# Attention with group normalisation: the maxima run ahead of the scores by 12 slots instead of 14

## The chip, the cores and the metric

One Trainium2 chip, all 8 of its cores. Each core works on one image and they exchange nothing. The metric is the device time in microseconds of the slowest core; lower is better.

## What is computed

For each image x (384 channels, 1024 pixels), 32-group normalisation, attention with 8 heads of 48 channels over the 1024 pixels, a projection with bias, and the residual:

```python
def _L0_conv_ref(x, w_qkv, w_proj, b_proj):
    tokens = x.reshape(B, C, N).transpose(0, 2, 1)
    qkv = tokens @ w_qkv.T
    qkv = qkv.reshape(B, N, 3, nh, hd).transpose(2, 0, 3, 1, 4)
    q, k, v = (qkv[0], qkv[1], qkv[2])
    attn = jnp.einsum('bhnd,bhmd->bhnm', q, k) * SCALE
    attn = jax.nn.softmax(attn, axis=-1)
    out = jnp.einsum('bhnm,bhmd->bhnd', attn, v)
    out = out.transpose(0, 2, 1, 3).reshape(B, N, C)
    out = out @ w_proj.T + b_proj
    return out.transpose(0, 2, 1).reshape(B, C, H, W)
...
x = x + _L0_conv_ref(_gn(x), L0_conv_w_qkv, L0_conv_w_proj, L0_conv_b_proj)
```

## The kernel before

Numbers are held as pairs of a high and a low 16-bit part, and products of pairs are made from three or so plain products. The pixels are 8 tiles of 128 (NT), or 2 halves of 512 (NH). A head has HS = 16 steps: for each half of the queries, 8 tiles of keys. All 8 heads have STEPS = 128 steps, and HALVES = 16 halves, numbered n.

The kernel makes two passes over the score matrix. The first finds the maximum of each query's scores: `max_chunk` (line 467) writes into `sm_ps`, ScalarE takes `relu` of one product into `excess` (line 635), VectorE joins both and reduces to `max_row` (`block_max`, line 771, one for two chunks), and after 8 chunks it scales them to `max_neg` (`half_maxima`, line 779). TensorE transposes them (`max_turn`, line 442), VectorE copies the transposed maxima from PSUM into `max_t` (line 751), and SyncE sends them as a row into `qx` (`row`, line 320), where they are one more row of the queries. The second pass makes the true scores with that row included (`scores`, lines 484 and 485, into `score_ps`). ScalarE takes the exponential into `p_f` (line 613). GpSimd (line 975), or VectorE for the steps in `DVE_PAIRS` (line 785), makes the low part `p_lo`. TensorE multiplies both by the values (`values`, lines 498 and 500, into `o_ps`). At a half's end ScalarE copies `o_vlow` (619), VectorE makes `o_den` and `o_sum` (793, 794), GpSimd divides into `o_n` (962), ScalarE writes `o_hi` (625) and GpSimd `o_lo` (969).

The order is written out by hand in slots. In slot s TensorE does, in this order: `scores(s - FIRST)`, `max_chunk(s)`, the auxiliary units listed for the slot, and `values(s - FIRST - LAG)` with LAG = 6. Nothing is reordered at run time: each engine works in order and waits on semaphores. The auxiliary units (list `AUX`) are the transposes of the maxima ("max_turn" n in slot 8 for n = 0, then 8n + 9), the projections of the values ("v" units 0 to 15 in slots 3, 5, 9, 11, 13, 14, 20, 23, 27, 30, 38, 46, 54, 62, 70, 84; line 354), those of queries and keys ("qk", in slots -1, 1, 18, 21, 34, 42, 50, 58; line 365), and the turns of the output ("turn", line 450), whose slots follow from FIRST. VectorE empties the bank of a "max_turn" in its next slot, ahead of that slot's `block_max`, and the bank of the others two slots on, behind it (line 743 for values, 740 for queries and keys, 753 for turns).

Waits that matter here: the first score of a half waits for `row_done`, the landing of its row; any score waits for the exponential two steps earlier (two banks of `score_ps`); `values(g)` waits for `p_lo` of its step, and in the first half of head 0 also for VectorE's step on value unit g; a slot's `max_chunk` waits for the bank of `sm_ps` to be read; "max_turn" waits for `max_neg`.

A "slot" is this unit of the order, and "step" g is the one that `scores`, `exp`, `p_low` and `values` count in; score step g stands in slot g + FIRST.

Of the kernel before, what the change touches and what calls it, by code (L numbers as in the profile page):

```python
# [6 lines left out]
def groupnorm_attention_kernel(nc: bass.Bass, x, w_qkv_t, w_proj_t, bias, out):  # L7
# [20 lines left out]
    NT = N // P  # L28
# [9 lines left out]
    HS = NT * NH  # L38
    STEPS = HEADS * HS
    HALVES = HEADS * NH  # L40
    FIRST = NT + 6
    LAG = 6
    DRAIN = 5
    PRING = 8
# [25 lines left out]
    AUX += [(s, "qk", QK_BEFORE + i) for i, s in enumerate((-1, 1, 18, 21, 34, 42, 50, 58))]  # L70
    TURN_SLOT = [FIRST + HS * heads + LAG + DRAIN + 2 for heads in (-(-(t + 1) * P // D) for t in range(CT - 1))]
    AUX += [(TURN_SLOT[t] + 2 * part, "turn", 2 * t + part) for t in range(CT - 1) for part in range(2)]
# [60 lines left out]
    with ctx:  # L133
# [217 lines left out]
        def _(pe):  # L351
# [52 lines left out]
            def w_all_sum(i):  # L404
                pe.wait_ge(wsum_done, i + 1)
                if i == PROJ:
                    pe.wait_ge(w_scaled, V + 1)
                nc.tensor.matmul(w_all[i], ones[:], w_sum[:, i:i + 1], start=True, stop=True).then_inc(wall_done, 1)
# [143 lines left out]
            w_all_sum(PROJ)  # L552
            for s in range(min(AUX_IN_SLOT.keys() - {BEFORE}), FIRST + STEPS):
                g = s - FIRST
                if g >= 0:
# [23 lines left out]
        def _(act):  # L579
# [5 lines left out]
            def w_high(n):  # L585
                i, t, o = W_HIGHS[n]
                st, hi, _lo = mats[i]
                act.wait_ge(w_scaled, i + 1)
                nc.scalar.activation(hi[:, t, o], st[:, t, o], ACT.Copy, scale=w_down[:, i:i + 1]).then_inc(whi_ready, 1)
# [61 lines left out]
            w_high(ALL_V)  # L651
            for s in range(FIRST + STEPS + LAG + DRAIN):
                g = s - FIRST
                if 0 <= g < STEPS:
# [20 lines left out]
        def _(dve):  # L675
# [215 lines left out]

            for s in range(FIRST + STEPS + LAG + DRAIN + 1):
                g = s - FIRST
# [90 lines left out]
def build_program(nc, x_shape, wqkv_shape, wproj_shape, bias_shape):  # L984
    F32 = mybir.dt.float32
    x = nc.dram_tensor("x", x_shape, F32, kind="ExternalInput").ap()
    w_qkv_t = nc.dram_tensor("w_qkv_t", wqkv_shape, F32, kind="ExternalInput").ap()
    w_proj_t = nc.dram_tensor("w_proj_t", wproj_shape, F32, kind="ExternalInput").ap()
    bias = nc.dram_tensor("bias", bias_shape, F32, kind="ExternalInput").ap()
    out = nc.dram_tensor("out", x_shape, F32, kind="ExternalOutput").ap()  # L990
    groupnorm_attention_kernel(nc, x, w_qkv_t, w_proj_t, bias, out)
# [21 lines left out]
```

## Time and profile before

| | us |
|---|---|
| median of 3 runs | 205.93 (205.9 to 206.04) |
| the profiled execution | 207.84 |
| its span, on core 6, the slowest | 206.4 |
| spans of the other seven cores | 203.5 to 204.3 |

The profiled execution is a run of its own. Its span reaches from the first to the last instruction of a core. The difference of 1.4 us to its time lies outside the span. TensorE (PE in the rows) is busy for 185.7 us of the span of core 6, VectorE (DVE) for 141.7, ScalarE (ACT) for 134.6 and GpSimd (POOL) for 131.1.

### The profile page before, as it was taken

How to read it: one execution, taken by the hardware profiler on the slowest of the kernel's cores; microseconds unless marked ns; L12 is line 12 of the kernel's file. 1: busy time of each engine (PE TensorE's matmuls, PEld its weight loads, DVE VectorE, ACT ScalarE, POOL GpSimd, SP SyncE). 2: the span in 40 equal slices, each digit the busy share in tenths (PEclk: the TensorE clock that was granted, in tenths of full speed). 3: DMA queues.
4: the chain of work that ended last, by engine and by line, in shares of the span. 5: the costliest groups of instructions: out<-in, count | busy, mean ns of one | idle time of the engine just before them, and what ended most of it. 6: DMA issues, size and time to landing. Idle time of an engine off the chain costs nothing.

```text
span 206.4 us, 4914 instructions; the slowest of 8 cores (203.5 to 206.4 us)
## 1 busy us (share of the span) xinstructions
PE 185.7 (90%) x1832; PEld 109.5 (53%) x1832; DVE 141.7 (69%) x338; ACT 134.6 (65%) x274; POOL 131.1 (64%) x137
## 2 busy tenths in 40 slices
PE   0069978999999999999999999999999899999990
PEld 0056434553567565656566666655556446566550
DVE  3569988548458656678657497677767678979362
ACT  2059483257578868686767878787978786766210
POOL 8900050005729678689777999989999985894100
PEclk9999999599999999999999999999999999999999
DMA  6991016100114240000014404000000000000044
GB/s 129 268 320 46 2 38 154 40 0 0 43 24 109 61 97 20 3 3 0 5 38 79 115 5 112 0 3 3 3 0 3 0 3 0 3 2 3 0 152 154
DMA packets 6303, 10.55 MB, mean 51 GB/s; under 512 B 1160, under 2 KB 2312, under 8 KB 6280
## 3 DMA queue, kind: packets, MB, share of 16 engines
q1 hardware_dynamic: 6280, 10.24, 18.7%
q8 instruction: 14, 0.23, 0.5%
q14 instruction: 9, 0.07, 0.1%
HBM read 3.93 MB, written 1.57 MB: 27 GB/s over the span
## 4 chain that ended last, share of the span: by engine, by line
PE 80%; DMA 6%; DVE 5%; ACT 3%; SPq 2%; POOL 1%; issue 1%; DVEq 0%; ACTq 0%; POOLq 0%
PE sm_ps L467 13%; PE score_ps L484 13%; PE score_ps L485 13%; PE o_ps L498 11%; PE aux_ps L365 8%; PE aux_ps L354 7%; PE o_ps L500 5%; DMA p_f<-w_qkv_t 5%; DMA qx<-max_t 2%; PE o_ps L402 1%; PE score_ps L528 1%; PE aux_ps L528 1%; PE o_ps L528 1%; PE score_ps L365 1%; SPq L324 1%; ACT qk L605 1%
## 5 line engine op out<-in xcount | busy, mean ns | idle before, releaser
L975 POOL TENSOR_TENSOR p_lo<-p_f 128x512 f16<-128x512 f32 x86 | 99.7, 1182 | 30.3 <-ACT p_f L613 29.9
L613 ACT ACTIVATE p_f<-score_ps 128x512 f32<-128x512 f32 x128 | 76.6, 605 | 30.1 <-PE score_ps L485 28.5
L771 DVE CUSTOM_DVE_ANT_0 pair_max<-sm_ps,excess 128x512 bf16<-128x512 f32 x64 | 44.1, 689 | 42.6 <-ACT excess L635 33.7
L498 PE MATMUL o_ps<-v_sb,p_f 128*128 128x97 f16 x512 | 52.4, 205 | 0.0
L500 PE MATMUL o_ps<-v_sb,p_lo 128*128 128x49 f16 x512 | 49.5, 184 | 0.0
L484 PE MATMUL score_ps<-qx,kx 97*128 97x512 f16 x128 | 48.3, 377 | 1.2 <-DMA qx<-max_t 0.7
L485 PE MATMUL score_ps<-qx,kx 96*128 96x512 f16 x128 | 48.5, 379 | 0.0
L498 PEld LDWEIGHTS o_ps<-v_sb,p_f 128*128 128x128 bf16 x512 | 41.7, 97 | 12.0 <-DVE p_lo L785 0.2
L500 PEld LDWEIGHTS o_ps<-v_sb,p_lo 128*128 128x128 f16 x512 | 38.9, 96 | 11.3
L635 ACT ACTIVATE excess<-sm_ps 128x512 f32<-128x512 f32 x64 | 38.3, 598 | 9.4 <-PE sm_ps L467 9.4
L785 DVE TENSOR_TENSOR p_lo<-p_f 128x512 f16<-128x512 f32 x42 | 39.5, 952 | 1.2 <-ACT p_f L613 1.2
L467 PE MATMUL sm_ps<-kx,qx 96*128 96x512 f16 x56 | 21.2, 378 | 0.0
L467 PE MATMUL sm_ps<-k_diff,qx 96*128 96x512 f16 x56 | 21.1, 378 | 0.0
L969 POOL TENSOR_TENSOR o_lo<-o_n,o_hi 128x192 f16<-128x192 f32 x15 | 10.4, 693 | 8.4 <-ACT o_hi L625 8.4
L484 PEld LDWEIGHTS score_ps<-qx,kx 97*128 97x128 f16 x128 | 12.3, 96 | 2.4 <-DMA qx<-max_t 0.9
L955 POOL TENSOR_SCALAR x_res<-x_res,bias_sb 128x1024 f32<-128x1024 f32 x3 | 3.3, 1121 | 15.3 <-DVE wqkv_lo L715 15.3
L962 POOL TENSOR_TENSOR o_n<-o_sum,o_den 128x192 f32<-128x192 f32 x15 | 9.5, 635 | 5.4 <-DVE o_den L793 5.4
L354 PE MATMUL aux_ps<-wqkv_hi,h_hi 128*128 128x192 f16 x48 | 12.4, 259 | 0.3 <-DVE qk L740 0.3
L485 PEld LDWEIGHTS score_ps<-qx,kx 96*128 96x128 f16 x128 | 12.3, 96 | 0.5
L354 PE MATMUL aux_ps<-wqkv_hi,h_lo 128*128 128x192 f16 x48 | 12.5, 260 | 0.0
L354 PE MATMUL aux_ps<-wqkv_lo,h_hi 128*128 128x192 f16 x48 | 12.4, 258 | 0.0
L365 PE MATMUL aux_ps<-h_hi,wqkv_hi 128*128 128x512 f16 x30 | 10.9, 392 | 0.0
(138 smaller groups left out, 242.2 us busy)
## 6 DMA issues: line engine op xcount, KB each, us to landing
kx<-qk SPq DMA_DIRECT2D x12, 192.0 KB, 3.3
p_f<-w_qkv_t SPq DMA_DIRECT2D x3, 576.0 KB, 9.4
x_res<-x SPq DMA_DIRECT2D x6, 256.0 KB, 6.0
out<-x_res SPq DMA_DIRECT2D x6, 256.0 KB, 2.4
qx<-qk SPq DMA_DIRECT2D x12, 96.0 KB, 2.3
wp_st<-w_proj_t SPq DMA_DIRECT2D x1, 576.0 KB, 11.2
kx<-qk SPq DMA_DIRECT2D x4, 128.0 KB, 2.5
qx<-qk SPq DMA_DIRECT2D x4, 64.0 KB, 2.0
```

The costliest lines, as they stand in the source:

```text
L354: mm = nc.tensor.matmul(ps_ap, lhs, rhs, start=(n == 0), stop=(n == len(terms) - 1))
L365: mm = nc.tensor.matmul(bank[:], (wqkv_hi, wqkv_lo)[w][:, t, o], (h_hi, h_lo)[h][:, t, c], start=(first and n == 0), stop=(last and n == l ...
L467: nc.tensor.matmul(sm_ps[second][:], q[:, nt * P:(nt + 1) * P], k[:, tokens(1)] if second else k_diff[0:rows, u % 2, :], start=True, stop= ...
L484: nc.tensor.matmul(score_ps[g % RING][:], kx[u][0:XR + 1, 0, m], qx[u][0:XR + 1, c], start=True, stop=False)
L485: nc.tensor.matmul(score_ps[g % RING][:], kx[u][0:XR, 1, m], qx[u][0:XR, c], start=False, stop=True).then_inc(score_full, 1)
L498: nc.tensor.matmul(bank[:, q * VW:q * VW + 2 * D + 1], p_hi[:, r, c], v_sb[:, mt, u, 0:2 * D + 1], start=(mt == 0 and q == 0), stop=False, ...
L500: mm = nc.tensor.matmul(bank[:, q * VW + D:q * VW + 2 * D + 1], p_lo[:, r, c], v_sb[:, mt, u, D:2 * D + 1], start=False, stop=(mt == NT - ...
L613: nc.scalar.activation(p_f[:, g % PRING, :], score_ps[g % RING][:], ACT.Exp, scale=SCALE).then_inc(p_ready, 1)
L635: nc.scalar.activation(excess[:, k % 2, :], sm_ps[0][:], ACT.Relu).then_inc(excess_ready, 1)
L771: nc.vector.tensor_tensor_reduce(pair_max[:, k % 2, :], sm_ps[1][:], excess[:, k % 2, :], 1.0, LEAST, ALU.add, ALU.max, max_row[:, n % 2, ...
L785: nc.vector.tensor_tensor(p_lo[:, r, :], p_f[:, r, :], p_hi[:, r, :], ALU.subtract).then_inc(plo_dve, 1)
L975: nc.gpsimd.tensor_tensor(p_lo[:, r, :], p_f[:, r, :], p_hi[:, r, :], ALU.subtract).then_inc(plo_pool, 1)
```

## The change

FIRST, the number of slots by which the maxima run ahead of the scores, goes from NT + 6 = 14 to NT + 4 = 12.

```diff
@@ -38,7 +38,7 @@
-    FIRST = NT + 6
+    FIRST = NT + 4
     LAG = 6
     DRAIN = 5
```

All that is placed by g moves two slots earlier against all that is placed by s: scores, exponentials, low parts, value products, the steps at a half's end, and the turns of the output, of which the first two go from slots 75 and 77 to 73 and 75 and the next two from 123 and 125 to 121 and 123. The maxima and the other auxiliary units keep their slots. The program ends two slots earlier.

On VectorE, around the row's copy of half 7 (line 751). Before:

```order
L779 TENSOR_SCALAR max_neg<-max_row 128x4
L743 TENSOR_TENSOR v_sb<-aux_ps,v_sb 128x4x48
L785 TENSOR_TENSOR p_lo<-p_f 128x512
L771 ISA pair_max,max_row<-sm_ps,excess 128x512
L771 ISA max_row 128x1
L785 TENSOR_TENSOR p_lo<-p_f 128x512
L751 COPY max_t<-aux_ps 4x128
L771 ISA pair_max,max_row<-sm_ps,excess 128x512
```

And now:

```order
L779 TENSOR_SCALAR max_neg<-max_row 128x4
L785 TENSOR_TENSOR p_lo<-p_f 128x512
L743 TENSOR_TENSOR v_sb<-aux_ps,v_sb 128x4x48
L771 ISA pair_max,max_row<-sm_ps,excess 128x512
L771 ISA max_row 128x1
L751 COPY max_t<-aux_ps 4x128
L771 ISA pair_max,max_row<-sm_ps,excess 128x512
```

The two low parts of a pair stood in slots 8n+8 and 8n+9; they stand in 8n+6 and 8n+7 now, and none stands between the block maximum of slot 8n+9 and the copy.

On TensorE, from the transpose of half 2 in slot 25 to slot 26 (`o_ps0` collects the first half of head 0, `o_ps1` the second). Before:

```order
L442 MATMUL aux_ps0<-ident,max_neg 4x128
...
L498 MATMUL o_ps0<-v_sb,p_f 128x97
L500 MATMUL o_ps0<-v_sb,p_lo 128x49
L484 MATMUL score_ps0<-qx0,kx0 128x512
L485 MATMUL score_ps0<-qx0,kx0 128x512
L467 MATMUL sm_ps0<-k_diff,qx1 128x512
L498 MATMUL o_ps0<-v_sb,p_f 128x97
```

And now:

```order
L442 MATMUL aux_ps0<-ident,max_neg 4x128
...
L498 MATMUL o_ps0<-v_sb,p_f 128x97
L500 MATMUL o_ps0<-v_sb,p_lo 128x49
L484 MATMUL score_ps0<-qx0,kx0 128x512
L485 MATMUL score_ps0<-qx0,kx0 128x512
L467 MATMUL sm_ps0<-k_diff,qx1 128x512
L498 MATMUL o_ps1<-v_sb,p_f 128x97
```

The value products of slot 25 were those of step 5; now they are those of step 7, the last of their half, as the next go to `o_ps1`.

## Rows read from the trace of the kernel before

**Rows 1.** Page, part 1: busy us (share of the span) and instructions.
```profile
PE 185.7 (90%) x1832; PEld 109.5 (53%) x1832; DVE 141.7 (69%) x338; ACT 134.6 (65%) x274; POOL 131.1 (64%) x137
```

**Rows 2.** Cores with span and clock; then core 6 in one window (columns: Rows 3).
```profile
core 6: 206.4 us, clock 0.982
core 7: 204.3 us, clock 0.998
...
36.00:45.00 9.00, 8.70 (x53) 4.79 (x51) 4.96 (x17) 3.02 (x7) 0.00 (x0) 0.67 0.08 23
```

**Rows 3.** Windows, core 0: length, busy PE, PEld, DVE, ACT, POOL, clock, DMA.
```profile
38.00:42.50 4.50, 4.47 (x40) 2.89 (x38) 3.22 (x10) 1.77 (x5) 0.00 (x0) 1.00 0.00 0
42.50:142.00 99.50, 99.49 (x1048) 59.60 (x1047) 67.62 (x171) 75.94 (x162) 79.68 (x77) 1.00 0.17 38
142.00:166.00 24.00, 22.78 (x257) 12.80 (x256) 16.22 (x42) 19.80 (x42) 22.09 (x23) 1.00 0.01 2
```

**Rows 4.** Timeline, core 0, PE: start, length, engine, line [idle before <-releaser].
```profile
108.55 0.38 PE L484 MATMUL score_ps<-qx,kx 97*128 97x512 f16 x1
...
109.28 0.22 PE L442 MATMUL aux_ps<-ident,max_neg 128*4 128x128 f16 x1
109.72 0.38 PE L484 MATMUL score_ps<-qx,kx 97*128 97x512 f16 x1
...
111.57 0.38 PE L484 MATMUL score_ps<-qx,kx 97*128 97x512 f16 x1
```

**Rows 5.** Timeline, core 0, VectorE, at the same place.
```profile
109.49 0.69 DVE L771 CUSTOM_DVE_ANT_0 pair_max<-sm_ps,excess 128x512 bf16<-128x512 f32 x1
...
110.10 0.90 DVE L785 TENSOR_TENSOR p_lo<-p_f 128x512 f16<-128x512 f32 x1
110.92 0.21 DVE L751 COPY max_t<-aux_ps 4x128 f16<-4x128 f16 x1
```

**Rows 6.** Timeline, core 0: the row of half 11 and its score's weight load.
```profile
145.42 0.20 DVE L751 COPY max_t<-aux_ps 4x128 f16<-4x128 f16 x1
...
147.28 0.10 PEld L484 LDWEIGHTS score_ps<-qx,kx 97*128 97x128 f16 x1 [0.45 <-DMA qx<-max_t]
```

**Rows 7.** Chain of work, core 6: one qk unit, one v unit, one turn.
```profile
71.21 1.95 PE aux_ps L365 x9
...
76.86 0.74 PE aux_ps L354 x9
...
122.11 0.45 PE aux_ps L450 x8
```

**Rows 8.** Timeline, core 0: value products of slot 25, VectorE's step on unit 7.
```profile
58.72 0.22 PE L498 MATMUL o_ps<-v_sb,p_f 128*128 128x97 f16 x1
...
59.39 0.35 DVE L743 TENSOR_TENSOR v_sb<-aux_ps,v_sb 128x192 f16<-128x192 f32 x1
```

**Rows 9.** Timeline, core 0, halves 10 to 13; last, VectorE's low parts, ns min/median/max.
```profile
138.92 0.38 PE L484 MATMUL score_ps<-qx,kx 97*128 97x512 f16 x1
...
158.72 0.35 ACT L625 CAST o_hi<-o_n 128x192 f16<-128x192 f32 x1 [1.56 <-POOL o_n L962]
...
164.03 0.10 PEld L484 LDWEIGHTS score_ps<-qx,kx 97*128 97x128 f16 x1 [0.46 <-DMA qx<-max_t]
...
L785 DVE TENSOR_TENSOR p_lo<-p_f x42: 668/896/1553, 46.5 to 187.7; 128x512 f16<-128x512 f32 x42
```

**Rows 10.** Timeline, core 0: the row of half 15 and scores up to its first.
```profile
175.36 0.59 DVE L779 TENSOR_SCALAR max_neg<-max_row 128x4 f16<-128x4 f32 x1
177.40 0.20 DVE L751 COPY max_t<-aux_ps 4x128 f16<-4x128 f16 x1
...
177.96 0.38 PE L484 MATMUL score_ps<-qx,kx 97*128 97x512 f16 x1
...
178.67 0.38 PE L484 MATMUL score_ps<-qx,kx 97*128 97x512 f16 x1
...
180.67 0.38 PE L484 MATMUL score_ps<-qx,kx 97*128 97x512 f16 x1
```

## The prediction

> **What bounds the kernel now.** I read the page first. TensorE is busy for 90% of the span, and no other engine comes near [rows 1]. Next the spans of the cores: core 6 is the slowest, at a mean clock of 0.982; the others lie close together, core 7 being the longest of them with 204.3 us [rows 2]. Core 6 lost its time between 36 and 45 us, where its granted clock averaged 0.67 while TensorE was busy for 8.70 of 9.00 us, so it was not idling before the clock fell [rows 2]. Every time below is therefore read on core 0, whose clock was 1.000 throughout. What lies outside a span is 207.84 - 206.4 = 1.4 us; 204.3 + 1.4 = 205.7 us is what an undisturbed execution would give, against the median of 205.93 us. I add the sum to the median.
>
> The table by stage on core 0 is what decides [rows 3]. From 38.0 to 42.5 us, the stretch just ahead of the first score, TensorE is busy for 4.47 of 4.50 us; from there to 142 us for 99.49 of 99.50. Only from 142 to 166 us does it lose more than a microsecond. TensorE works in order without a hole, so the time of the program is the sum of its instructions plus its waits.
>
> **The change, part by part.** It removes and adds no instruction. It moves all scores, exponentials, low parts, value products and what follows them two slots earlier against the maxima.
>
> *The two slots saved are worth nothing by themselves.* Before the change, TensorE is already full in slots 12 and 13 (they begin at about 41 us, inside the full stretch of [rows 3]). Each score put there pushes the rest back by its own duration, and at the end two slots fewer lack a maxima product. The work is the same and there is no hole to put it in: 0. A gain of up to 0.2 us could hide in gaps too short to show as idle time.
>
> *The row must travel in three slots instead of five.* For half n, the maxima are transposed on TensorE in slot 8n+9 (line 442), VectorE copies them in its slot 8n+10 (line 751), SyncE sends them into `qx` (line 320), and the first score of the half waits for that landing. That score stood in slot 8n+14 and will stand in slot 8n+12. I take half 7 of the old trace: the transpose starts at 109.28 us, and the score of slot 68 = 8x7+12 starts at 111.57 us, so TensorE will ask for the row 2.29 us after the transpose [rows 4]. A plain slot is (111.57 - 109.72) / 2 = 0.93 us long, and one with a transpose 109.72 - 108.55 = 1.17 [rows 4]. The row's own path: VectorE begins the block maximum of that slot at 109.49, 0.21 us after the transpose; 0.61 us later, at 110.10, it can take the next instruction [rows 5]. Before the change that is a low part (`p_lo`, 0.90 us); with FIRST = 12 these low parts stand two slots earlier and the copy follows directly. From the copy's start to the score that waits for the landing is 147.28 - 145.42 = 1.86 us; that is one of the two places where the row ended a real wait [rows 6]. Sum: 0.21 + 0.61 + 1.86 = 2.68 us, against 2.29: a wait of **0.39 us**. Other work of TensorE in slots 8n+9 to 8n+11 covers it: a unit of queries and keys takes 1.95 us, one of values 0.74, a turn of the output 0.45 [rows 7]. By the slots in the listing, halves 1, 3, 4, 5 and 6 have the first, half 2 the second, and half 8 has two turns, which FIRST moves there. Nothing covers halves **7, 9, 10, 11, 12 and 13**: 6 x 0.39 = **2.3 us**. The ends are 0.2 each (the block maximum finds its input early) and 0.7 each (it is late, or is held behind a low part): 1.2 to 4.2 us.
>
> The page "DMA: Bandwidth & Descriptors" of the Trainium skill (section "Anatomy of one DMA") gives about 2.0 us of fixed cost for a transfer, fitted for transfers issued by GpSimd. The row here shows 1.86 - 0.20 = 1.66 us from the copy's end to the score, issue by SyncE included [rows 6]; by the page's figure each of the six waits would be at least 0.34 us longer and the sum 2.0 us higher.
>
> *The eighth value product of head 0 catches up with its values.* Value unit 7 is multiplied in slot 23 and its VectorE step (line 743) stands in slot 25, behind that slot's block maximum. `values(7)` stood in slot 27; it moves into slot 25. In the old trace the value products of slot 25 start at 58.72 us, and the step on `v_sb` runs from 59.39 to 59.74 [rows 8]: TensorE will wait about **1.0 us**. The low part that VectorE must do ahead moves with FIRST; a contended one could make it 1.5, and 0.8 is the other end. This wait pushes the maxima with it, so it is paid once.
>
> *Halves 14 and 15.* For half 14 the two turns of the second output tile give cover: 2.29 + 2 x 0.45 = 3.19 us [rows 7]. But with the denser list of low parts near the end, one stands ahead of the copy, where before there was none: 2.68 plus 0.67 to 1.55 (the shortest and the longest low part of VectorE, [rows 9]) is 3.35 to 4.23 us, a wait of 0.2 to 1.0; I take 0.4. For half 15 two low parts will stand between `max_neg` and the copy; before there is one and a copy into `ot`, and the row's copy starts at 177.40 [rows 10]. Two low parts from about 175.95 on end at 177.3 to 179.0, and with 1.86 the row lands at 179.2 to 180.9. TensorE will ask two slots of 178.67 - 177.96 = 0.71 us earlier than 180.67, at 179.25 [rows 10]: 0 to 1.6 us, and I take 0.4, near the lower end, as one of the two has a ready input and a free engine. Together **0.8 us**.
>
> The page "SBUF — State Buffer" (section "SBUF: two separate sides") of the Trainium skill says that VectorE and GpSimd hold a shared port exclusively, so a low part on both at once makes the second wait. By that, the upper ends of the last paragraph are what a collision costs; the trace agrees, with low parts of 0.67 to 1.55 us for one shape [rows 9].
>
> *What goes away.* From the first score of half 10 (138.92) to that of half 13 (164.03) TensorE needs 25.11 us for 24 slots [rows 9]. At 0.93 us each, plus 1.17 - 0.93 = 0.24 for each of three transposes, they would take 23.0: **2.0 us** or a little more are waits. Two of them are for the row (at 147.28 and 164.03, with 0.45 and 0.46 us of idle weight loading), one is for an exponential that stood behind `o_hi`, which waited 1.56 us for GpSimd [rows 6, 9]. GpSimd is behind because it is full there, 22.09 of 24 us [rows 3]. The new waits of halves 7 to 12 come ahead of that and give GpSimd time to catch up, so I count the old 2.0 us as replaced and not as added to: -2.0. If they stay, this term is 0.
>
> Sum: 0 + 2.3 + 1.0 + 0.8 - 2.0 = +2.1 us. 205.93 + 2.1 = **208.0 us**.
>
> **The rivals.** *The row comes in time.* The block maximum is the only thing ahead of the copy, and its input may be ready sooner, or the stalls of one half may give slack for the next. Then the six waits vanish together with the old 2.0 us, and what is left is the wait of 1.0 for `values(7)`: 205.93 + 1.0 - 2.0 = 204.9 us, faster. It decides once the path falls below 2.29 us. Against it: of the 2.68 us, 1.86 are the copy with its transfer and 0.61 the block maximum, and neither depends on the order.
>
> *Everything cancels.* If the waits are only 0.2 us each and halves 14 and 15 are covered: 1.2 + 1.0 - 2.0 = +0.2, 206.1 us, no change that can be told.
>
> *The delays feed each other.* `o_hi` on ScalarE now stands in slot 8n+5, ahead of the input of the last block maximum of a half, where it stood in 8n+7. When GpSimd is late, the transpose itself is late, and TensorE waits at the transpose and again for the row. Then the old 2.0 us stay and the new ones are added: +4.1, or 210.0 us; with the upper ends 212 us. For it speaks the wait of 1.56 us [rows 9]; against it, that GpSimd's lateness is just what waits of TensorE relieve.
>
> *The clock.* A clock of 0.67 for 9 us, as on core 6, costs about 2 us [rows 2]. I see nothing that ties it to waits of 0.4 us: it fell while TensorE was busy.
>
> **How the numbers follow.** Forecast (net +1.0 to +3.5): 0.60. Delays that feed each other: 0.18. Everything cancels: 0.10. The row in time: 0.12. The likeliest gives 208.0 us. The range 206.0 to 210.4 takes in the cancelling case, the forecast and the lower part of the feeding case, and leaves out the faster case and the worst sums, about 0.2. About 0.2% (0.4 us) is what a measurement of this kernel can tell from no change: faster 0.12, same 0.09, slower 0.79.
>
> **What would show it.** Right: in the profile after, the weight load of `score_ps` (line 484) waits for the transfer `qx<-max_t` in halves 7 and 9 to 13, some 0.2 to 0.5 us each; a value product near 59 us waits for `v_sb` (line 743) for about 1 us; the wait of `o_hi` for GpSimd shrinks from 1.56 us; the copy (line 751) starts right behind the block maximum; TensorE is as full as before between 38 and 56 us. Wrong: no wait for `qx<-max_t` around 112 us, or a release path other than 2.68 us; waits of TensorE at the transpose (line 442) of more than 0.3 us, which is the feeding case; or the span shorter with TensorE's total busy time lower, which would mean that work was saved where I count none.

## The result, and the profile after

| | before | after |
|---|---|---|
| median us | 205.92 (205.77 to 206.04) | 215.46 (215.02 to 215.78) |
| the profiled execution | 207.84 | 215.78 |
| its slowest span | 206.4, core 6 | 214.3, core 6 |

The ratio is 1.046, 95% interval 1.044 to 1.049. The kernel became 9.5 us slower; 2.1 were forecast, and 215.46 us lies far above the range.

The list of cores of the kernel after splits the loss in two:

```profile
core 1: 214.1 us, clock 0.988
...
core 3: 211.4 us, clock 0.997
...
core 5: 213.3 us, clock 0.987
core 6: 214.3 us, clock 0.988
```

Cores 1, 5 and 6 have the lowest mean clock and the longest spans. The other five lie between 210.5 and 211.9 us, where the undisturbed cores of before lay at 203.5 to 204.3. Core 3 went from 203.9 to 211.4: **7.5 us** that no clock explains. The rest, some 2 to 3 us, is what the three slow cores have on top; part of it is clock, and part was there before the changed stage began (below).

**Where TensorE waits.** Part 1 of the page, core 6, to set against [rows 1]:

```profile
PE 187.1 (87%) x1832; PEld 109.4 (51%) x1832; DVE 136.1 (63%) x338; ACT 134.6 (63%) x274; POOL 130.9 (61%) x137
```

The instructions are the same and the share of TensorE fell from 90% to 87%. The windows of core 3 for the stages of [rows 3] (same columns):

```profile
38.00:42.50 4.50, 4.46 (x31) 2.35 (x31) 2.84 (x8) 1.73 (x5) 0.00 (x0) 1.00 0.00 0
42.50:142.00 99.50, 94.49 (x985) 56.59 (x984) 61.80 (x157) 71.71 (x154) 73.92 (x72) 1.00 0.16 37
142.00:166.00 24.00, 22.03 (x254) 13.02 (x254) 14.38 (x41) 19.02 (x40) 22.52 (x24) 1.00 0.01 2
```

The stage that was full, 42.5 to 142 us, has lost 5.0 us of TensorE: 94.49 busy where 99.49 were. The stretch ahead of the first score is as full as it was. The waits of core 3 (instruction, line, what it waits for: us in all, times, longest):

```profile
PEld score_ps L484 <- DMA qx<-max_t: 4.9, 8, 1.2
PEld aux_ps L365 <- DVE v_sb L743: 3.2, 2, 2.1
ACT o_hi L625 <- POOL o_n L962: 1.5, 2, 1.2
PEld o_ps L498 <- DVE v_sb L743: 1.1, 1, 1.1
PEld aux_ps L442 <- DVE v_sb L743: 0.8, 1, 0.8
```

and the same view of the kernel before:

```profile
ACT o_hi L625 <- POOL o_n L962: 4.1, 4, 1.6
PEld score_ps L484 <- DMA qx<-max_t: 0.9, 2, 0.4
PEld aux_ps L365 <- DVE v_sb L743: 0.5, 1, 0.5
PEld aux_ps L442 <- DVE v_sb L743: 2.5, 6, 0.4
```

Three things are to be seen. The wait for the row is there, eight times, and is larger than forecast. Waits of *auxiliary units* (lines 365 and 442) for VectorE's step at line 743 have grown long. The kernel before had them too, but at 0.5 us or less each, and TensorE itself had work behind them: it was busy for 99.49 of 99.50 us. Now one is 2.1 us, and no term of the prediction speaks of them. And `o_hi` waits less for GpSimd, as the prediction said.

From start to start of the scores on core 3 the holes are, in us of TensorE:

| | forecast | core 3 |
|---|---|---|
| rows of halves 7, 9 to 13 (.86, .43, 1.20, .38, .57, .38) | 2.3 | 3.8 |
| rows of halves 14 and 15 (.89, .41) | 0.8 | 1.3 |
| `values(7)` in slot 25 | 1.0 | 1.1 |
| turn in slot 17 and qk unit in slot 18, for `v_sb` | none | 1.15 |
| qk unit in slot 50, for `v_sb` | none | 1.63 |
| turn of the output in slot 73, for `v_sb` | none | 0.55 |
| transpose of half 12, for `max_neg` | none | 0.4 |
| the old waits, replaced | -2.0 | -2.1 |
| sum | +2.1 | +7.8 |

(7.5 us is the difference of the spans; the last 0.3 lie in the start.)

**A row, half 7.** TensorE, then VectorE, then the weight load of the score, core 3 (columns as in [rows 4]); the rows that answer to [rows 4 and 5]:

```profile
114.70 0.22 PE L442 MATMUL aux_ps<-ident,max_neg 128*4 128x128 f16 x1
```

```profile
113.75 0.80 DVE L779 TENSOR_SCALAR max_neg<-max_row 128x4 f16<-128x4 f32 x1
114.47 0.68 DVE L785 TENSOR_TENSOR p_lo<-p_f 128x512 f16<-128x512 f32 x1
115.07 0.34 DVE L743 TENSOR_TENSOR v_sb<-aux_ps,v_sb 128x192 f16<-128x192 f32 x1
115.33 0.68 DVE L771 CUSTOM_DVE_ANT_0 pair_max<-sm_ps,excess 128x512 bf16<-128x512 f32 x1
115.94 0.20 DVE L751 COPY max_t<-aux_ps 4x128 f16<-4x128 f16 x1
```

```profile
117.84 0.10 PEld L484 LDWEIGHTS score_ps<-qx,kx 97*128 97x128 f16 x1 [0.82 <-DMA qx<-max_t]
```

The block maximum and the transfer are as forecast: 115.94 - 115.33 = 0.61 us and 117.84 - 115.94 = 1.90 us. What is not is the start of the block maximum: 115.33 - 114.70 = 0.63 us after the transpose, where the sum has 0.21. The same two instructions stand between `max_neg` and it as before, a low part and the step on `v_sb`. But `max_neg` itself, 128x4, takes 0.80 us; before, on core 0, it took 0.17. Here a low part of GpSimd is under way when `max_neg` starts; it ends at 114.53 us and `max_neg` at 114.55. Before, GpSimd stood idle until 108.46:

```profile
113.49 1.04 POOL L975 TENSOR_TENSOR p_lo<-p_f 128x512 f16<-128x512 f32 x1
```

```profile
108.37 0.17 DVE L779 TENSOR_SCALAR max_neg<-max_row 128x4 f16<-128x4 f32 x1
...
108.46 0.55 POOL L969 TENSOR_TENSOR o_lo<-o_n,o_hi 128x192 f16<-128x192 f32 x1 [1.14 <-ACT o_hi L625]
```

So the path is 3.14 us and not 2.68. Half 7 is not alone: over its 15 instructions on core 3 `max_neg` has a median of 0.59 us, where it had 0.17, as GpSimd's low parts moved two slots with FIRST and `max_neg` did not.

**Slot 50, the longest hole.** VectorE, then TensorE's weight load, core 3:

```profile
91.22 0.80 DVE L779 TENSOR_SCALAR max_neg<-max_row 128x4 f16<-128x4 f32 x1
91.93 0.68 DVE L785 TENSOR_TENSOR p_lo<-p_f 128x512 f16<-128x512 f32 x1
92.53 2.19 DVE L715 SCALAR_TENSOR_TENSOR wp_lo<-wp_st,w_down,wp_hi 128x1152 f16<-128x1152 f32 x1
94.65 0.34 DVE L743 TENSOR_TENSOR v_sb<-aux_ps,v_sb 128x192 f16<-128x192 f32 x1
```

```profile
95.05 0.10 PEld L365 LDWEIGHTS aux_ps<-h_hi,wqkv_hi 128*128 128x128 f16 x1 [2.13 <-DVE v_sb L743]
```

The same place before, core 0:

```profile
87.50 0.17 DVE L779 TENSOR_SCALAR max_neg<-max_row 128x4 f16<-128x4 f32 x1
87.57 1.77 DVE L715 SCALAR_TENSOR_TENSOR wp_lo<-wp_st,w_down,wp_hi 128x1152 f16<-128x1152 f32 x1
```

The qk unit of slot 50 needs the PSUM bank that the step at line 743 in slot 48 empties. Ahead of it stands one low part of the projection's weights (`wp_lo`, line 715). FIRST = 12 has put the low part of step 33, 0.68 us, ahead of both, and the other two take longer: `max_neg` 0.80 for 0.17 us, `wp_lo` 2.19 for 1.77. From the start of `max_neg` to the end of the step at line 743 it is 3.77 us, before 2.11. TensorE stood still for 1.63 us, from 93.4 to 95.05.

**The clock.** The windows of core 1, on which TensorE waited at the same slot, and of core 3 (columns of [rows 3]; the column behind POOL is the granted clock):

```profile
92.00:96.00 4.00, 2.43 (x25) 1.05 (x23) 3.97 (x7) 2.87 (x6) 4.00 (x4) 1.00 0.01 2
96.00:100.00 4.00, 3.94 (x18) 1.62 (x19) 0.74 (x4) 0.00 (x0) 1.63 (x2) 0.57 0.00 0
```

```profile
96.00:100.00 4.00, 4.00 (x46) 2.34 (x45) 1.70 (x5) 2.09 (x5) 2.04 (x3) 1.00 0.00 0
```

On cores 1, 5 and 6 the granted clock drops to 0.5, which is 1.2 GHz of 2.4, for 3.4 us, from about 95 to 96 us on, right behind that wait. Core 3, with the same wait, keeps its clock. A matmul of slot 50's unit takes 0.63 us on core 1 and 0.38 on core 3, and the whole unit, up to the next value product, 3.64 against 1.95. The three cores are just the slow ones. From the start of this unit to the score of slot 67, the last ahead of half 7's row, five cores need 21.01 us and cores 5, 6 and 1 need 22.60, 22.68 and 22.70: the drop costs 1.6 to 1.7 us. The rest of what they have on top was there earlier, as their first `max_chunk` starts at 30.1, 30.9 and 31.0 us, on core 3 at 29.4. Whether the wait is the cause needed runs.

### The profile page after: what moved, and what is told of

Read it like the earlier page. It is cut to its first block, busy times and chain, and to the rows that moved or that the text cites. A ratio compares the mean times of both kernels' runs of the same rounds, so it can differ in the third digit from the quotient of the medians.

```text
span 214.3 us, 4914 instructions; the slowest of 8 cores (210.5 to 214.3 us)
## 1 busy us (share of the span) xinstructions
PE 187.1 (87%) x1832; PEld 109.4 (51%) x1832; DVE 136.1 (63%) x338; ACT 134.6 (63%) x274; POOL 130.9 (61%) x137
## 4 chain that ended last, share of the span: by engine, by line
PE 41%; DMA 6%; DVE 5%; issue 1%; ACT 1%; DVEq 0%; ACTq 0%
PE score_ps L484 8%; PE score_ps L485 7%; PE o_ps L498 6%; DMA qx<-max_t 6%; PE sm_ps L467 6%; PE o_ps L500 3%; PE aux_ps L365 3%; DVE p_lo L785 2%; PE aux_ps L354 1%; PE score_ps L528 1%; PE o_ps L528 1%; DVE pair_max L771 1%; PE aux_ps L450 1%; PE aux_ps L528 1%; PE aux_ps L539 1%
## 5 line engine op out<-in xcount | busy, mean ns | idle before, releaser
L975 POOL TENSOR_TENSOR p_lo<-p_f 128x512 f16<-128x512 f32 x86 | 97.6, 1157 | 36.9 <-ACT p_f L613 36.5
L613 ACT ACTIVATE p_f<-score_ps 128x512 f32<-128x512 f32 x128 | 77.3, 604 | 42.5 <-PE score_ps L485 40.8
L785 DVE TENSOR_TENSOR p_lo<-p_f 128x512 f16<-128x512 f32 x42 | 33.5, 809 | 2.1 <-ACT p_f L613 2.1
L969 POOL TENSOR_TENSOR o_lo<-o_n,o_hi 128x192 f16<-128x192 f32 x15 | 12.1, 808 | 9.5 <-ACT o_hi L625 9.5
L365 PE MATMUL aux_ps<-h_hi,wqkv_hi 128*128 128x512 f16 x30 | 12.4, 448 | 2.2 <-DVE v_sb L743 2.2
L354 PE MATMUL aux_ps<-wqkv_hi,h_hi 128*128 128x192 f16 x48 | 11.9, 247 | 0.3 <-DVE qk L740 0.3
L354 PE MATMUL aux_ps<-wqkv_hi,h_lo 128*128 128x192 f16 x48 | 11.8, 246 | 0.0
L354 PE MATMUL aux_ps<-wqkv_lo,h_hi 128*128 128x192 f16 x48 | 11.8, 245 | 0.0
```

Of the source, the lines that this page charges most:

```text
L354: mm = nc.tensor.matmul(ps_ap, lhs, rhs, start=(n == 0), stop=(n == len(terms) - 1))
L365: mm = nc.tensor.matmul(bank[:], (wqkv_hi, wqkv_lo)[w][:, t, o], (h_hi, h_lo)[h][:, t, c], start=(first and n == 0), stop=(last and n == l ...
L613: nc.scalar.activation(p_f[:, g % PRING, :], score_ps[g % RING][:], ACT.Exp, scale=SCALE).then_inc(p_ready, 1)
L785: nc.vector.tensor_tensor(p_lo[:, r, :], p_f[:, r, :], p_hi[:, r, :], ALU.subtract).then_inc(plo_dve, 1)
L975: nc.gpsimd.tensor_tensor(p_lo[:, r, :], p_f[:, r, :], p_hi[:, r, :], ALU.subtract).then_inc(plo_pool, 1)
```

## The experiments

The theory: the loss is VectorE's queue. FIRST moves low parts ahead of steps for which TensorE waits: the row's copy, and the emptying of banks that auxiliary units want; and the longest such wait, in slot 50, also costs clock. Each run was timed beside the kernel before on its chip. Ratios are against that.

**1. `wp_lo` out of the way.** Edit of the kernel after:

```diff
-                if s == PROJ_SLOTS[-1] + 4:
+                if s == PROJ_SLOTS[-1] + 16:
```

> The changed kernel (FIRST = 12), with the one VectorE step that makes the low part of the projection weights (wp_lo, line 715) moved from slot 48 to slot 60. Theory: in the changed kernel TensorE waits 1.63 us at 93.4 us, ahead of the query and key unit of slot 50, for the step on v_sb that stands behind wp_lo; that wait lets the granted clock fall to 1.2 GHz on cores 1, 5 and 6 just behind it, and those are the slowest cores (214.1, 213.3, 214.3 us against 210.5 to 211.9 of the others). Then this kernel has neither the wait nor the dip: 215.5 - 1.6 - 2.4 = 211.5 us. Rival: the dips come by chance as on core 6 of the kernel before, and only the wait goes: 213.8 us. If wp_lo does as much harm in slot 60, the time stays at 215.5.

Measured 212.68 us, ratio 1.033 (1.029 to 1.036), 2.8 us less than after. The wait in slot 50 is gone; one of 0.49 us appears at some 110.9 us, where the step stands now. No core shows the drop of the clock in mid-run, and all spans lie between 210.1 and 211.3 us. Core 3, which had the wait without the drop, went from 211.4 to 210.3: some 1.1 us is the wait less the new one, and the other 1.7 is what the drop costs on the slowest core.

**2. The wait alone, in the kernel before.** A second step of the size of `wp_lo`, on VectorE in slot 48, with its output unused:

```diff
                 if s == PROJ_SLOTS[-1] + 4:
+                    dve.wait_ge(whi_ready, ALL_PROJ + CT)
+                    nc.vector.scalar_tensor_tensor(ot[:, 0, :, 0:C], wp_st[:], w_down[:, 3:4], wp_hi[:], ALU.mult, ALU.subtract)
```

> The kernel before (FIRST = 14), with a second VectorE step of the size of wp_lo in slot 48, ahead of it, writing into a part of ot that is not used yet. It lengthens nothing but VectorE's queue there. Theory: TensorE then waits some 1.3 to 1.7 us for v_sb at about 90 us, as in the changed kernel, and the granted clock falls behind it on some cores: 205.9 + 1.5 + 2.4 = 209.8 us. Rival (the dip has nothing to do with the wait): 207.4 us. If the wait does not arise: 205.9.

Measured 209.86 us, ratio 1.018 (1.015 to 1.022); the four executions took 209.56, 209.59, 210.13 and 235.45 us, and the ratio leaves the last one out. The wait of slot 50 is 2.12 us on every core. Two of the cores:

```profile
core 1: 205.2 us, clock 1.000
...
core 5: 208.1 us, clock 0.992
```

and core 5 in its windows:

```profile
88.00:92.00 4.00, 2.40 (x25) 1.05 (x23) 3.96 (x5) 2.80 (x6) 3.68 (x3) 1.00 0.01 2
92.00:96.00 4.00, 3.48 (x12) 1.32 (x13) 3.22 (x7) 0.00 (x0) 2.54 (x2) 0.57 0.00 0
```

Together with experiment 1 this answers the question of the clock. The kernel before, which keeps its clock here, loses it on three cores (2, 5 and 7) once TensorE is made to wait at this place; the other five do not lose it. Counted as above, up to the score of slot 67, these three need 22.42 to 22.64 us where the five need 20.98: behind one wait of 2.12 us the drop costs 1.4 to 1.7 us more.

**3. The low part instead of `wp_lo`.** The other of the two things in front of slot 50's bank: step 32 and 33 go to GpSimd.

```diff
-    DVE_PAIRS = {0, 8, 16, 24, 32, 40, ...
+    DVE_PAIRS = {0, 8, 16, 24, 40, ...
```

> The changed kernel (FIRST = 12), with the low parts of steps 32 and 33 on GpSimd instead of VectorE. wp_lo stays in slot 48. Theory: what makes TensorE wait 1.63 us at slot 50 is that the change put the low part of step 33 (VectorE's slot 47) ahead of wp_lo and the step on v_sb; without it the wait is some 0.7 us shorter, under 1.0 us, and the clock stays up on all or nearly all cores: 215.5 - 0.8 - 2.4 = 212.3 us. Rival: wp_lo alone makes the wait and the low part only fills VectorE's idle time: the wait stays at 1.6 us, the dips too: 215.4 us.

Measured 212.06 us, ratio 1.030 (1.027 to 1.033). The wait is 0.74 us, and the clock is 1.000 on all eight cores, the slowest of which takes 210.4 us.

So either of the two taken away suffices: it is their sum that makes the wait long.

**4. The low parts of steps 0, 1, 8 and 9 to GpSimd.**

```diff
-    DVE_PAIRS = {0, 8, 16, 24, ...
+    DVE_PAIRS = {16, 24, ...
```

> The changed kernel (FIRST = 12), with the low parts of steps 0, 1, 8 and 9 given to GpSimd, which is idle there, instead of VectorE. Theory: the waits of TensorE for v_sb at 47.4 and 48.7 us (0.36 and 0.55 us) come from the low parts of steps 0 and 1, which now stand in VectorE's slots 14 and 15, ahead of the steps that free the banks; they go, and about 1.1 us with them: 214.4 us. The wait of 1.0 us at 61.4 us, of values(7), stays, since only that slot's block maximum stands ahead of its step. Rival: the low parts of steps 8 and 9 are what makes values(7) wait, and both go: 213.3 us.

Measured 214.76 us, ratio 1.044 (1.041 to 1.047), 0.7 less than after. Of the holes in slots 17 and 18 the second, of 0.55 us, is gone; 0.36 stays, against the expectation, and so does `values(7)` with 1.0: that wait is for the value unit's own step behind the block maximum, not for a low part. A wait of 1.21 us at the transpose of half 15, for `max_neg`, is new, and the one of 0.70 us for the row of half 14 is gone. The 1.63 us of slot 50 are there on all eight cores, and only core 4 loses its clock behind them.

**5. The row's copy ahead, and `values(7)`.** Value units 6 and 7 in slots 19 and 22, and the copy of the transposed maxima in the transpose's own slot, ahead of the block maximum that stood before it:

```diff
-    ... (3, 5, 9, 11, 13, 14, 20, 23, 27, ...
+    ... (3, 5, 9, 11, 13, 14, 19, 22, 27, ...
-        return slot + (1 if kind == "max_turn" else 2)
+        return slot + (0 if kind == "max_turn" else 2)
```

> The changed kernel (FIRST = 12), with VectorE's copy of the transposed maxima (line 751) moved from slot 8n+10 to slot 8n+9, ahead of that slot's block maximum; value units 6 and 7 go from slots 20 and 23 to 19 and 22, which this order needs. Theory: the row of each half starts 0.5 us or more earlier, so the waits for qx<-max_t in halves 7 and 9 to 15 (5.4 us of idle weight loading in the changed kernel) shrink to under 1.5 us in all, and the wait of 1.0 us of values(7) for v_sb goes: 215.5 - 4 - 1 = 210.5 us, with the wait at slot 50 and the clock dip still there. Rival: the block maximum that now waits for the transpose makes max_chunk wait in turn, and half of it comes back: 213 us.

Measured 212.18 us, ratio 1.031 (1.027 to 1.035), 3.3 less than after. Waits of core 1:

```profile
PEld score_ps L484 <- DMA qx<-max_t: 0.6, 2, 0.4
PEld score_ps L484 <- ACT p_f L613: 0.8, 1, 0.8
PE aux_ps L442 <- DVE max_neg L779: 1.0, 3, 0.4
```

The row's wait fell from 4.9 us to 0.6 and the time by 3.3 in all. Some of it is clock: in the profiled execution the 1.63 us of slot 50 cost no core its clock, and core 0 alone lost it, at 35 us, as core 6 did in the kernel before. Core 3, which kept its clock in both, went from 211.4 to 208.9, 2.5 us. The rest came back where the rows' waits had hidden it: 0.71 us for an exponential at 147.8, which is the wait of [rows 9], and three transposes with 0.31 to 0.36 each, one of which stood in the kernel after too. The wait of `values(7)` stayed at 0.92 in the new slots.

**6. The same edit in the kernel before.**

> The kernel before (FIRST = 14), with the copy of the transposed maxima (line 751) ahead of the block maximum of slot 8n+9 instead of a slot later, and value units 6 and 7 in slots 19 and 22 (this order needs it). Theory: the waits for the row in halves 11 and 13, 0.64 us each from start to start, go: 204.5 us. Rival: GpSimd is full from 142 to 166 us and its lateness takes their place (the row waits were giving it time): 205.7 us, no change.

Measured 205.48 us, ratio 0.9974 (0.9963 to 0.9985). The two old waits for the row are gone and the one for the exponential stays, 0.7 us. Of the old 2.0 us the rows' own part was small.

**7. Rows and `wp_lo` together.** Experiment 1, and the copy in the transpose's slot behind slot 60:

```diff
-        return slot + (1 if kind == "max_turn" else 2)
+        return slot + ((0 if slot > 60 else 1) if kind == "max_turn" else 2)
```

> The changed kernel (FIRST = 12) with wp_lo in slot 60, as in the run a_wplo_late (212.7 us), plus only the early copy of the maxima for the halves from slot 61 on. It prices the late rows by themselves. Theory: counted from start to start of the scores, the eight late rows cost 5.1 us in the changed kernel, and taking them away brings back most of the 2.0 us that the kernel before loses because GpSimd is behind: 212.7 - 5.1 + 2.0 = 209.6 us. Rival (nothing comes back, the row waits are simply added): 207.6 us. Other rival (they cost nothing, because GpSimd sets the pace there anyway): 212 us.

Measured 209.98 us, ratio 1.018 (1.016 to 1.021). Against experiment 1 this takes 2.7 us for 5.1 us of late rows. On core 4, from 142 to 166 us (columns of [rows 3]):

```profile
142.00:166.00 24.00, 22.26 (x253) 12.70 (x250) 16.89 (x43) 18.83 (x40) 22.62 (x24) 1.00 0.01 2
```

GpSimd is full, 22.62 of 24 us, and TensorE has holes again, 1.74 us of them where [rows 3] has 1.22: 0.71 for the exponential and 1.03 in three transposes that wait for `max_neg`. The replaced 2.0 us of the prediction are real in size: take the new waits away and others of about the old sum come, the exponential's among them.

**8. One slot instead of two.**

```diff
-    FIRST = NT + 4
+    FIRST = NT + 5
```

> FIRST = NT + 5 = 13, the step between. Theory (each row has the path of 2.68 us and more against what the slots give): with one more slot of 0.93 us the rows of halves 7 and 9 to 15 land in time except where VectorE is late, the wait at slot 50 depends on the low parts ahead of wp_lo: between 205.5 and 209 us. Rival (the cost goes with the number of slots saved): half way, 210.7 us.

Measured 220.3 us, ratio 1.068 (1.063 to 1.072): slower than 12 slots, against both expectations. Waits of core 2:

```profile
PEld sm_ps L467 <- DVE max_row L771: 10.0, 12, 1.2
PEld score_ps L484 <- DMA qx<-max_t: 1.5, 5, 0.3
```

The row's wait follows the slots as both theories have it, 1.5 us in place of 4.9. But `max_chunk` now waits for VectorE twelve times, probably because with an odd shift the low parts fall into the other slots of the pair of chunks. It is not a dose of the same thing. And the clock falls again: all eight cores have a wait of 1.92 us at a transpose near 187 us, and on six of them the granted clock is at 0.5 behind it. The slowest, core 3 with 220.6 us, has a second such drop behind the 1.60 us of slot 50, which all eight have too. Core 1:

```profile
188.00:192.00 4.00, 3.55 (x30) 2.14 (x31) 1.63 (x4) 1.24 (x3) 1.32 (x2) 0.60 0.01 2
```

**9. Two slots more than before.**

```diff
-    FIRST = NT + 6
+    FIRST = NT + 8
```

> FIRST = NT + 8 = 16: the maxima lead by two slots more than before. Theory: two more slots of 0.93 us for every row and bank, so no wait for qx<-max_t is left, and TensorE has no more work than before: 205.7 - 1.3 = 204.4 us. Rival: the lead is neutral where rows are in time, but the low parts and half ends fall on other slots of the maxima and make waits of their own, as with FIRST = 13: over 206.5 us.

Measured 209.99 us, ratio 1.019 (1.017 to 1.021). No wait for a row is left, and core 0 waits elsewhere:

```profile
PEld sm_ps L467 <- DVE max_row L771: 4.4, 7, 1.5
PEld aux_ps L365 <- DVE qk L740: 1.7, 2, 1.2
```

The lead is not a dial that is better the farther it is turned. What decides is which steps of VectorE come to stand next to each other, and of the four leads tried, 12, 13, 14 and 16, the hand-written lists fit 14 best.

**10. All mends at once.** Edits of experiments 1, 4 and 5:

> The changed kernel (FIRST = 12) with all repairs together: wp_lo in slot 60, the copy of the maxima ahead of the block maximum of slot 8n+9, value units 6 and 7 in slots 19 and 22, and the low parts of steps 0, 1, 8, 9 on GpSimd. Theory: the waits are what the change costs, and the two slots saved bring nothing by themselves; without slot 50's wait and the clock dip (2.8 us less in the run with wp_lo alone), the row waits (3.3 less in the run with the early copy) and those at 47 to 49 us (1.1), it comes to 208.3 us, and under no circumstances below 205. Rival (a shorter lead saves time once its waits are gone): 204 us or less.

Measured 212.74 us, ratio 1.032 (1.029 to 1.035), where 208.3 was expected. The copy moved forward in half 2 too, and its transfer meets the other transfers that SyncE issues there: on core 3 the copy ends at 61.06 us, and the row is issued at 64.14, behind four issues for keys that end at 64.10. Core 3, waits and a window:

```profile
PE score_ps L484 <- DMA qx<-max_t: 2.0, 1, 2.0
```

```profile
65.00:69.00 4.00, 3.08 (x15) 1.44 (x16) 0.42 (x1) 1.53 (x4) 0.16 (x1) 0.60 0.59 132
```

The hole is 2.01 us on core 3, 63.9 to 65.9, and 2.06 on core 0, and behind it the clock is at 0.5 on these two. Cores 2 and 5 have the longest holes, 2.48 and 2.45 us, and keep their clock. The other five executions, all of them longer, have four to six cores with a mean clock of 0.992 or lower.

**11. The same without that hole.** Experiments 4 and 7, and value unit 14 in slot 66 for 70:

> The changed kernel (FIRST = 12), repaired another way: wp_lo in slot 60, low parts of steps 0, 1, 8, 9 on GpSimd, value unit 14 in slot 66 instead of 70 (the output's first turn waited 0.47 us for its bank), and the early copy of the maxima only for the halves from slot 61 on, with value units 6 and 7 where they were. The wait of 2.5 us for the row of half 2 seen in the first repair should not arise. Theory (the two saved slots bring nothing): what is left is 0.4 us at slot 17, 1.1 at values(7) and 1.3 at the late transposes and exponentials, no dip: 206.5 to 208 us. Rival (a shorter lead saves time once its waits are gone): under 205 us.

Measured 207.8 us, ratio 1.007 (1.005 to 1.010). This is the best kernel with 12 slots that was tried, and it is still slower than 14.

**12. What the study teaches, on the kernel before.** The copy in the transpose's slot behind slot 60, and more low parts on VectorE, to relieve GpSimd:

```diff
-        return slot + (1 if kind == "max_turn" else 2)
+        return slot + ((0 if slot > 60 else 1) if kind == "max_turn" else 2)
-    ... 64, 72, 80, 88, 96, 102, ...
+    ... 64, 70, 76, 82, 88, 94, 98, 102, ...
```

> The kernel before (FIRST = 14), with the early copy of the maxima from slot 61 on and with denser low parts on VectorE: pairs 70, 76, 82, 88, 94, 98 in place of 72, 80, 88, 96. Theory: the kernel before loses some 2.0 us between 142 and 166 us, two thirds of it to rows that come late and one third to GpSimd being behind; both go: 204.0 us. Rival: the low parts fall on slots of VectorE in which the block maxima are due and new waits arise: 206 us or more.

Measured 203.35 us (203.25 to 203.83), ratio 0.987 (0.985 to 0.989): faster than both kernels. Core 2 has no holes left in the late stage; 23.98 us busy for the 22.78 of [rows 3]:

```profile
142.00:166.00 24.00, 23.98 (x271) 13.60 (x269) 19.68 (x48) 21.44 (x46) 22.21 (x23) 1.00 0.01 2
```

## Why the prediction was wrong

**The sign and the bound were right.** Slower was forecast with 0.79, and TensorE is the engine whose waits add up. *The two slots saved are worth nothing*: right, as far as the runs go. TensorE's busy time on core 3 is 184.54 us, before it was 183.70, so no work was saved; the stretch from 38 to 42.5 us is as full as it was, and experiment 11, with most of the waits mended, is still slower than 14 slots. But the sign that the prediction gave for it, TensorE as full as before between 38 and 56 us, did not come: it stands still for 0.36 us at 47.4 and 0.56 at 48.7, the waits of slots 17 and 18.

**The step that failed: what TensorE waits for.** The change part by part looked for VectorE's late steps at two places, the row's copy and `values(7)`, and called the halves with an auxiliary unit covered. It did not go through the auxiliary units themselves. They too wait, for the bank that VectorE empties two slots later, and FIRST moves low parts ahead of just those steps. The trace of before showed the small form of it, idle weight loading of 0.5 us once at line 365 and of up to 0.4 six times at line 442. The four places in the table above, slots 17, 18, 50 and 73, cost 3.3 us, the largest error in the sum. Experiments 1 and 3 take away or shorten the wait of slot 50 and experiment 4 that of slot 18; the one of slot 73 went only together with others, in experiment 11, and no run took away that of slot 17.

**The row's wait: right mechanism, undersized.** *0.39 us* for each of six halves: measured 0.38 to 0.57 in four of them, which is the forecast and inside its range of 0.2 to 0.7, but 0.86 in half 7 and 1.20 in half 10. In half 7 the term "0.21 us after the transpose" was undersized: it became 0.63, since `max_neg` was held up for 0.6 us until a low part of GpSimd had ended. The prediction weighed such a collision for halves 14 and 15 and for a low part, and here it struck the smallest instruction of the chain, and ahead of the transpose. The wait of 0.86 lies above the upper end of 0.7. For half 10 the landing is late, as told in the last section. Halves 14 and 15 cost 1.3 and not 0.8, within the ends given. Together 5.1 for 3.1 us.

***Values(7)*, 1.0 us**: right, 1.09 us measured, and experiments 4 and 5 show that it hangs on the unit's own step.

**What goes away, -2.0**: right. With the new waits the exponential's is gone and `o_hi` waits for 1.5 us in all instead of 4.1; experiments 5 and 7 bring the exponential's back.

**The clock: the step that dismissed it failed.** "I see nothing that ties it to waits of 0.4 us" holds, as no clock fell behind a row's wait of 0.4 us. But the longest wait in the forecast was the 1.0 us of `values(7)`, since it missed slot 50, and so it gave the clock no chance. Behind one wait of 1.63 us the clock fell on three cores and cost them 1.6 to 1.7 us, and the metric is the slowest core. The Trainium skill, page "TensorE: Matmul & The Clock Gate", section "Part 1: The HAM clock gate", says that the array is at half rate in its idle state and that activity releases it; the traces agree in the two levels, 0.5 and 1.0, and in the kernel after the clock fell to the lower one right behind a wait.

The other ground that the prediction gave, that core 6 "was not idling before the clock fell", was misread: its window begins at 36 us, and the clock was down from 35.1 us on. Core 6 of the kernel before in two windows (columns of [rows 3]):

```profile
30.00:35.00 5.00, 4.09 (x23) 1.73 (x22) 4.72 (x12) 2.24 (x5) 0.00 (x0) 1.00 0.52 118
35.00:42.00 7.00, 6.74 (x37) 4.01 (x37) 3.50 (x10) 2.04 (x5) 0.00 (x0) 0.51 0.20 59
```

TensorE was idle for 0.9 of the five microseconds ahead of the fall. Core 7 was as idle there, busy for 4.10 of 5.00 us, and kept its clock, so what made core 6 slow [rows 2] is not settled by any run here.

**The rivals.** None came true. *The delays feed each other* came nearest with 210 to 212 us, but not by its mechanism: its sign, a wait of TensorE of more than 0.3 us at the transpose, came only just, with 0.31 us for `max_neg` in half 12, and the old waits did not stay. (The 0.36 us at the transpose of slot 17 were for `v_sb`.)

**By size.** Forecast 2.1 us; auxiliary units +3.3, rows +2.0, the transpose +0.4, smaller terms 0; this makes the 7.8 us of core 3 against 7.5 between the spans; and the clock 1.7 us more on the slowest core.

## What to carry to other kernels

When a change shifts one group of instructions against another, write down every step of the in-order engine between the two and ask for each who waits for it: not only for the wait that the change is about, but for the buffers that are emptied behind it. Read the waits by their longest member, too: several waits of 0.4 us cost their sum, while one of 1.6 us can cost its length and as much again in clock, and the slowest core pays. And a wait that is removed brings back the next one behind it, so 5.1 us of late rows were worth 2.7.

## What the hardware showed that was not expected

**The clock falls behind one wait.** In the profiled executions, after single holes of 1.63 us (after), 2.12 (experiment 2) and 1.92 us (experiment 8), the granted clock was 0.5 for about 3.4 us on 3, 3 and 6 of the 8 cores, though all of them had the hole. In experiment 10 the hole was 1.08 to 2.48 us, and two cores, with 2.01 and 2.06, lost their clock. The same 1.63 us took the clock of one core in experiment 4 and of none in experiment 5, so a hole of this length is a risk and not a fixed price. The mean clocks of the other executions say the same: the other three of the kernel after have 2, 1 and 3 cores at 0.986 to 0.988, and the four each of experiments 1 and 3, which lack the long hole, have none below 0.995. In experiment 3, with 0.74 us in slot 50 and nowhere a wait over 1.3 us between 42 us and the end of the scores, all eight stayed at 1.000. What chooses the cores was not tried.

**A row that lands late.** In half 10 the row takes not some 1.65 us from the copy's end to the weight load [rows 6] but 2.46 on core 3 and 2.65 on core 6; on all eight cores it is 2.46 to 2.65. Timeline of core 6, copy and weight load:

```profile
145.40 0.20 DVE L751 COPY max_t<-aux_ps 4x128 f16<-4x128 f16 x1
```

```profile
148.25 0.10 PEld L484 LDWEIGHTS score_ps<-qx,kx 97*128 97x128 f16 x1 [1.35 <-DMA qx<-max_t]
```

and one of the queues from 144 to 149 us (packets, MB, share of the 16 engines' time):

```profile
q14 instruction: 1, 0.01, 0.7%
```

The copy ends at 145.60, and the load begins at 148.25, 2.65 us on. The one packet on the instruction queue, 8 KB and 0.56 us long, starts at 146.88, the row's first packets at 146.91 to 146.98, and its last at 147.44, when that packet ends. That the one delays the other is read from this trace and was not tested alone.

**The same instruction at two prices.** A `max_neg` of 128x4 took 0.17 us and 0.80, and a `wp_lo` 1.77 and 2.19, in rows above. The long `max_neg` of half 7 started inside a low part of GpSimd and ended 0.02 us behind it. Those of halves 5 and 12 did the same: GpSimd's low parts ended at 92.00 and 159.04 us, and `max_neg`, with 0.80 and 0.94 us, at 92.02 and 159.06. The Trainium skill, page "SBUF — State Buffer", section "SBUF: two separate sides", says that VectorE, where its instruction uses both of its ports or reads two inputs from SBUF, and GpSimd hold a shared pair of ports for a whole instruction, and the other one waits; these rows agree with it, and no run here took GpSimd's work away to show it.
